# An fp32 graph-convolution kernel on one core: every fp32 transpose issued as two row halves, with groups, chunks and degrees regrouped around it

## The chip, the cores and the metric

The kernel runs on one core of one Trainium2 chip. The metric is the device time of one execution in microseconds (us). Instructions carry the line numbers of the kernel file, written L926 for line 926. TensorE is PE in the views, its weight loads are PEld, VectorE is DVE, ScalarE is ACT, GpSimd is POOL and the DMA-issuing SyncE is SP.

## The reference

```
Ws = 0.5 * (W + swapaxes(W, -1, -2))        # W = adj, 8 batches of 2048 x 2048, fp32
A  = sigmoid(U @ U.T)                       # U is 2048 x 16, the same for all batches
K  = Ws * A[None, :, :]
d  = rsqrt(maximum(K.sum(axis=-1), 1e-12))
K  = K * d[:, :, None] * d[:, None, :]
y  = w_scale * einsum('bnm,bmc->bnc', K, x) # x is 8 x 2048 x 64
out = layernorm(x + y)                      # over the last axis, eps 1e-5
```

All is fp32. K is symmetric, so only the upper half of its blocks has to be made.

## The kernel before, in words

**Tiles.** The 2048 x 2048 matrix is cut into 4 x 4 superblocks of 512 x 512. UNITS lists the ten upper ones (six off the diagonal, four on it). A unit is made in four chunks of 128 rows, so a batch has 40 chunks: 28 are 512 columns wide, and the diagonal ones also have four each of 384, 256 and 128 columns. S = (W + W.T) * A is kept in SBUF in `s_store`. The two units (0,1) and (2,3) have two places for it, the others one, which the next batch overwrites once the products that read it are done.

**Making a chunk.** SP loads a unit's block and its mirror block into `w_ring`, four slots of 1 MB, each filled by two DMAs of 512 KB. PE transposes the mirror block into a bank of the PSUM tensor `mirror` (`turn_mirror`, L926: up to four transposes of 128 x 128). DVE adds the natural block to it in PSUM (`add_mirror`, L616), then multiplies by A into `s_store` with a row sum on the side (`times_a`, L634, with its accumulator read). POOL adds the chunk to `colacc` for the column sums (L572). `mirror` has four banks, used in a ring over chunks, the two turned halves of y, the column sums and the degrees.

**Products.** x is scaled by the degrees into `x_scaled` (`scale_x`, L662). Each S block is used twice: as it lies ("natural", L981) and transposed ("back"): PE transposes its blocks into `turned` (`turn_back`, L968, one tile of 128 x 512 per bank), ACT copies them to SBUF (`copy_back`, L811), and PE multiplies (L986). A product's weights are 64 columns of x, and its output goes to one of two column halves of the array, called lanes here (`lane(J)`). An fp32 product is two weight loads and two matmul passes in the trace; an fp32 transpose is one load and one pass. The products of a batch are cut into 32 groups (`groups(STAGES)`); the transposes of group g+1 stand ahead of the products of group g.

**Degrees.** When all chunks of a batch are in, four products with a column of ones (`sum_columns`, L937) give the column sums in PSUM, ACT copies them (L800), PE turns them (L950), and DVE (`degrees`, L646 and on) and ACT (L804, the root) make d. DVE does this at the end of the batch, before the next batch's first chunk.

**Pipeline and order.** Step b makes the chunks of batch b, the products of batch p = b-1 and the layer norm of batch q = b-2. Steps 0 and 1 stand alone, steps 2 to 7 are a loop of three rounds of two, and steps 8 and 9 finish; step 8 has the products of the last batch alone. Step 0 also makes A: a chunk of logits is two bf16 matmuls (L901, L903) and a sigmoid on ACT. The order on PE is written by `tensor_order`, a planner that sets chunks and groups by assumed costs. The other engines have fixed places in the row of chunks or tiles (SCALE_Y_AT, MEAN_AT, COPY_SUMS_AT and so on). y of batch q is copied by ACT, turned by PE (`turn_y`, L960), scaled by DVE (L676) and normalised by POOL and DVE.

## Time and profile before

| what | value |
|---|---|
| median of 3 runs | 630.5 us (626.35 to 630.71) |
| the profiled execution's own time | 630.27 us |
| span of its trace | 628.5 us, 1.8 us less |
| mean granted TensorE clock | 0.944 of full |
| moved by DMA | 143.53 MB, 228 GB/s over the span |

The profile gives busy time by engine, by stretch of the span, and by group of instructions, the chain of waits, and a timeline in which neighbouring instructions of one line are merged. A matmul's shown duration contains the time its results need to leave the array, so matmuls overlap in the timeline. The pace of a stream is the distance between starts, not the duration.

### The profile page before, as it was taken

What the parts mean: (1) busy time and instruction counts of PE and PEld (TensorE: products, weight loads), DVE (VectorE), ACT (ScalarE), POOL (GpSimd) and SP (SyncE); (2) the same over time, 40 slices, a digit from 0 to 9 for tenths busy, and PEclk for the clock granted to TensorE, in tenths of its full rate; (3) what the DMA queues carried; (4) which work ended last, traced back from release to release, by engine and by line L of the source; (5) the groups of instructions that cost most, each with busy time, mean ns of one, the idle gap of its engine ahead of it and who ended that gap; (6) DMA issues with size and microseconds to landing.
All of it is one profiled execution on the core that took longest, in us unless ns stands there. A gap on an engine that the chain in (4) does not pass through costs nothing.

```text
span 628.5 us, 11868 instructions
## 1 busy us (share of the span) xinstructions
PE 597.7 (95%) x3558; PEld 322.2 (51%) x3558; DVE 417.7 (66%) x1103; ACT 189.0 (30%) x379; POOL 329.4 (52%) x296
## 2 busy tenths in 40 slices
PE   5999989999999999997999999997999999999993
PEld 4444445555555554654555564654556555545441
DVE  4666668675877488774877488674987488753122
ACT  4423322223222332222222332222222422224432
POOL 0455326552696458760696458761695368653100
PEclk9555599999999999998999999999999999999998
DMA  8788677974898859974899768976798679810100
GB/s 261 231 264 291 200 267 250 311 265 162 268 291 309 251 181 283 344 234 140 263 287 319 240 199 269 339 229 187 256 307 289 209 238 279 319 36 0 34 18 17
DMA packets 104972, 143.53 MB, mean 228 GB/s; under 512 B 39376, under 2 KB 39376, under 8 KB 104912
## 3 DMA queue, kind: packets, MB, share of 16 engines
q1 hardware_dynamic: 88208, 138.56, 67.7%
q10 hardware_dynamic: 16704, 4.20, 3.0%
q8 instruction: 35, 0.57, 0.3%
q14 instruction: 25, 0.20, 0.1%
HBM read 138.54 MB, written 4.19 MB: 227 GB/s over the span
## 4 chain that ended last, share of the span: by engine, by line
PE 86%; DMA 6%; DVE 4%; issue 3%; ACT 1%; SPq 0%; DVEq 0%
PE y L981 29%; PE mirror L926 24%; PE turned L968 16%; PE y L986 8%; DMA w_ring<-in_adj_dram 6%; PE mirror L960 2%; PE y L903 1%; PE mirror L937 1%; PE y L901 1%; PE turned L903 1%; DVE s_store L634 1%; DVE mirror L616 1%; PE turned L901 1%; PE mirror L950 1%; DMA res<-in_L_gnn_U_dram 1%
## 5 line engine op out<-in xcount | busy, mean ns | idle before, releaser
L572 POOL TENSOR_TENSOR colacc<-colacc,s_store 128x512 f32<-128x512 f32 (+3 forms) x221 | 235.5, 1066 | 101.1 <-DVE s_store L634 89.2
L616 DVE TENSOR_TENSOR mirror<-mirror,w_ring 128x512 f32<-128x512 f32 (+1 forms) x320 | 196.7, 616 | 99.1 <-PE mirror L926 91.0
L811 ACT ACTIVATE back<-turned 128x512 f32<-128x512 f32 (+3 forms) x288 | 144.5, 525 | 356.4 <-PE turned L968 355.6
L981 PE MATMUL y<-s_store,x_scaled 128*64 128x512 f32 (+3 forms) x640 | 219.1, 553 | 0.0
L926 PEld LDWEIGHTS mirror<-ident,w_ring 128*128 128x128 f32 x1088 | 126.1, 150 | 142.9 <-issue 73.7
L986 PE MATMUL y<-back,x_scaled 128*64 128x512 f32 (+3 forms) x576 | 199.3, 535 | 0.0
L926 PE MATMUL mirror<-ident,w_ring 128*128 128x128 f32 x1088 | 183.8, 301 | 12.6 <-issue 5.9
L634 DVE SCALAR_TENSOR_TENSOR s_store<-mirror,a_store 128x512 f32<-128x512 f32 (+1 forms) x320 | 191.6, 601 | 0.7 <-ACT a_store L781 0.7
L968 PE MATMUL turned<-ident,s_store 128*128 128x128 f32 x960 | 141.6, 276 | 0.5 <-issue 0.5
L968 PEld LDWEIGHTS turned<-ident,s_store 128*128 128x128 f32 x960 | 109.5, 141 | 34.5 <-ACT back L811 18.8
L563 POOL TENSOR_TENSOR colacc<-s_store 128x512 f32<-128x512 f32 (+1 forms) x32 | 36.4, 1138 | 123.3 <-DVE s_store L634 123.3
L981 PEld LDWEIGHTS y<-s_store,x_scaled 128*64 128x64 f32 x640 | 44.0, 135 | 38.6 <-issue 37.4
L986 PEld LDWEIGHTS y<-back,x_scaled 128*64 128x64 f32 x576 | 46.9, 135 | 23.0 <-issue 10.6
L517 POOL TENSOR_TENSOR res<-res,x_in 128x1024 f32<-128x1024 f32 x7 | 16.6, 2368 | 27.2 <-DVE res L676 27.2
L646 DVE TENSOR_TENSOR deg<-mirror,row_sum 128x16 f32<-128x16 f32 x8 | 1.4, 175 | 39.9 <-PE mirror L950 39.9
L634 DVE DVE_READ_ACCUMULATOR s_store<-mirror,a_store 128x1 f32 x320 | 26.5, 83 | 0.0
L702 DVE TENSOR_TENSOR w_ring<-mirror,d_scale 128x512 f32<-128x512 f32 x2 | 1.4, 692 | 30.0 <-PE mirror L960 30.0
L781 ACT ACTIVATE a_store<-y 128x512 f32<-128x512 f32 (+1 forms) x20 | 11.5, 577 | 20.5 <-PE y L903 20.5
L781 ACT ACTIVATE a_store<-turned 128x512 f32<-128x512 f32 (+2 forms) x20 | 9.8, 491 | 22.3 <-PE turned L903 22.2
L532 POOL TENSOR_TENSOR res<-res,rstd 128x1024 f32<-128x1024 f32 x7 | 13.3, 1904 | 6.0 <-ACT rstd L816 6.0
L525 POOL TENSOR_TENSOR res<-res,neg_mean 128x1024 f32<-128x1024 f32 x7 | 13.3, 1900 | 1.5 <-DVE neg_mean L685 1.5
L662 DVE TENSOR_TENSOR x_scaled<-x_in,d_half 128x512 f32<-128x512 f32 x16 | 10.3, 688 | 5.3 <-PE y L986 4.8
(70 smaller groups left out, 202.1 us busy)
## 6 DMA issues: line engine op xcount, KB each, us to landing
w_ring<-in_adj_dram SPq DMA_DIRECT2D x256, 512.0 KB, 6.1
x_in<-in_x_dram SPq DMA_DIRECT2D x8, 512.0 KB, 5.4
out_dram<-res ACTq DMA_DIRECT2D x7, 512.0 KB, 7.5
out_dram<-w_ring ACTq DMA_DIRECT2D x4, 128.0 KB, 2.1
res<-in_L_gnn_U_dram SPq DMA_DIRECT2D x1, 128.0 KB, 4.0
w_col<-in_L_gnn_w_scale_dram ACTq DMA_DIRECT2D x1, 0.5 KB, 3.1
```

The costliest lines, as they stand in the source:

```text
L517: pool.tensor_tensor(res[:, :, :], res[:, :, :], x_in[parity][:, :, :], ALU.add).then_inc(x_added, 1)
L525: pool.tensor_tensor(res[:, :, :], res[:, :, :], by_row(neg_mean), ALU.add).then_inc(centred, 1)
L563: pool.tensor_tensor(acc, chunk0[:, width0 - width:width0], chunk, ALU.add)\
L572: pool.tensor_tensor(acc, acc, chunk, ALU.add).then_inc(cols_added, 1)
L616: dve.tensor_tensor(bank, bank, w_blocks(m, k, first, KB), ALU.add).then_inc(summed, 1)
L634: dve.scalar_tensor_tensor(out=s_store[:, at:at + width], in0=mirror[:, mirror_bank(c), 0:width], scalar=1.0, in1=a_store[:, a0:a0 + width ...
L781: act.activation(a_store[:, a0:a0 + width], logit_bank(c)[:, 0:width], ACT.Sigmoid)\
L811: act.activation(back[:, n % BACK_SLOTS, 0:P * blocks], turned[:, n % BACK_BANKS, 0:P * blocks], ACT.Copy).then_inc(back_ready, 1)
L926: last = pe.transpose(mirror[:, mirror_bank(c), P * j - col0:P * j - col0 + P], w_blocks(m, j, k, k + 1), ident[:, :])
L968: last = pe.transpose(turned[:, n % BACK_BANKS, P * i:P * i + P], s_store[:, at:at + P], ident[:, :])
L981: pe.matmul(y[lane(J), J % 2, P * block0:SB], x_scaled[:, KB * I + k, :], s_store[:, at:at + SB - P * block0], start=first[J] == (g, "natu ...
L986: pe.matmul(y[lane(I), I % 2, 0:P * blocks], x_scaled[:, KB * J + k, :], back[:, n % BACK_SLOTS, 0:P * blocks], start=first[I] == (g, "back"),
```

## The change

- **Row halves.** Every fp32 transpose of a 128 x 128 block becomes two: rows 0 to 63 of the block with the upper quarter of the identity, and rows 64 to 127 with the lower one. Each has a weight load of 64 rows x 128 columns and a matmul of 64 columns, and the two halves write to two neighbouring PSUM banks. This holds for the mirror blocks, the back blocks, y and the column sums.
- **Pairs of chunks.** `mirror` is now two pairs of banks. `turn_pair` transposes two chunks at once (up to 16 halves), and DVE takes them as two adds and then two multiplications.
- **S in SBUF.** The add writes W + W.T to `s_store` and no longer to PSUM; the multiplication by A is done in place there. The pair of banks is free after the adds. The wait for the old products (`back_used`) moves from the multiplication to the add.
- **Groups of two tiles.** 16 groups in place of 32 (18 in place of 32 in the last step). The two tiles of a group lie side by side in the two `turned` banks, and both must be copied before the next group's transposes. The diagonal units' short tiles are joined, so a batch has 30 tiles in place of 36. A group's products are issued in two halves.
- **Order.** `tensor_order` now reads a table for each kind of step: m is a pair of chunks, t a group's transposes, g half a group's products, y both halves of y, s0 and s1 the column sums and their transpose, and a0 the first pair of the next batch.
- **Degrees.** Column sums go to `turned` and to a `back` slot. DVE makes the degrees after the adds of the next batch's second pair, and x_scaled after that pair's multiplications. `scale_y` is one operation over both banks.
- **Loop.** It covers steps 2 to 5 in two rounds; steps 6 and 7 are written out. A `sem_inc` on `turns_begun` follows the waits ahead of transposes inside the loop. The load of x waits for the residual of batch b-2.

```diff
-MIRROR_BANKS = 4
+MIRROR_PAIRS = 2
+H = P // 2
 def turn_mirror(b, c):          # now turn_pair(b, parity, m), for c in (2 * m, 2 * m + 1)
-    last = pe.transpose(mirror[:, mirror_bank(c), P * j - col0:P * j - col0 + P],
-                        w_blocks(m, j, k, k + 1), ident[:, :])
+    for h in range(2):
+        last = pe.transpose(banks[:, h, at:at + H], w_ring[row_half(h), load % W_SLOTS, j, P * k:P * k + P],
+                            ident[row_half(h), row_half(h)])
 def turn_back(...):             # now turn_group(p, parity, tiles)
-    last = pe.transpose(turned[:, n % BACK_BANKS, P * i:P * i + P], s_store[:, at:at + P], ident[:, :])
+    if tiles[0][0] == 0:
+        pe.wait_ge(deg_added, p + 1)
...
+    for h in range(2):
+        last = pe.transpose(turned[:, h, to:to + H], s_store[row_half(h), at:at + P],
+                            ident[row_half(h), row_half(h)])
 def add_mirror(...):
-    dve.tensor_tensor(bank, bank, w_blocks(m, k, first, KB), ALU.add).then_inc(summed, 1)
+    dve.tensor_tensor(row_halves(s_store[:, at:at + width]), mirrored_chunk(parity, c),
+                      row_halves(w_blocks(m, k, col0 // P, KB)), ALU.add).then_inc(summed, 1)
 def times_a(...):
-    dve.scalar_tensor_tensor(out=s_store[:, at:at + width], in0=mirror[:, mirror_bank(c), 0:width],
+    dve.scalar_tensor_tensor(out=chunk, in0=chunk,
 def step(b, parity):            # DVE
+    add_mirror(b, parity, 2 * m)
+    add_mirror(b, parity, 2 * m + 1)
+    if m == 0 and has(b, 2):
+        sum_rows(p)
+    if m == 1 and has(b, 2):
+        degrees(p)
+    times_a(b, parity, 2 * m)
+    times_a(b, parity, 2 * m + 1)
+    if m == 1 and has(b, 2):
+        scale_x(p, 1 - parity)
+        scale_y(q, parity)
 def all_steps(eng, step):
-    with eng.Fori(2, B - 1, 2) as b:
+    with eng.Fori(2, B - 3, 2) as b:
+ORDERS = {
...
+    "middle": """
+        m1 y0 m2 t0 t1 g0 g1 m3 t2 m4 g2 g3 t3 m5 g4 g5 m6 t4 g6 g7 m7 t5 g8 g9 t6 m8 g10 g11 m9 t7 g12 g13 m10
...
+        m19 t14 g26 a0 g27 t15 g28 g29 g30 s0 g31 s1""",
```

PE in the loop, at unit (0,2)'s products. A row "x8" is eight instructions in a row. Before, each group has four transposes and then two products that run in the two lanes:

```order
L926 MATMUL mirror<-ident,w_ring 128x128 x4
L968 MATMUL turned<-ident,s_store 128x128 x4
L981 MATMUL y<-s_store,x_scaled 64x512
L985 REGISTER_ALU
L986 MATMUL y<-back,x_scaled 64x512
```

Now two pairs of chunks or a pair and a group's two tiles stand together, and then four products:

```order
L976 MATMUL mirror<-ident,w_ring 128x64 x16
L1029 REGISTER_ALU
L1038 MATMUL turned<-ident,s_store 128x64 x16
L961 REGISTER_ALU
L969 ISA
L976 MATMUL mirror<-ident,w_ring 128x64 x16
L1046 MATMUL y<-s_store,x_scaled 64x512
L1053 REGISTER_ALU
L1054 MATMUL y<-back,x_scaled 64x512
L1046 MATMUL y<-s_store,x_scaled 64x512
L1054 MATMUL y<-back,x_scaled 64x512
```

The transposes have become twice as many with half the columns, and PE changes between transposes and products less often.

DVE at the change from one batch to the next. Before, the degrees close the batch, and the scaling of x opens the next:

```order
L634 SCALAR_TENSOR_TENSOR s_store,row_sums<-mirror,a_store 128x512 x2
L641 TENSOR_REDUCE row_sum<-row_sums 128x16
L646 TENSOR_TENSOR deg<-mirror,row_sum 128x16
L649 TENSOR_SCALAR deg_half<-deg 128x16
L651 RECIPROCAL deg_inv<-deg_half 128x16
L456 UNCONDITIONAL_BRANCH
L656 TENSOR_SCALAR d_half<-d 128x16
L658 ISA
L660 ISA
L662 TENSOR_TENSOR x_scaled<-x_in,d_half 128x2x256 x2
```

Now the same operations stand behind the next batch's first four adds:

```order
L661 TENSOR_TENSOR s_store<-mirror,w_ring 128x2x4x64 x2
L688 TENSOR_TENSOR deg<-turned,row_sum 128x16
L691 TENSOR_SCALAR deg_half<-deg 128x16
L693 RECIPROCAL deg_inv<-deg_half 128x16
L667 REGISTER_ALU
L674 SCALAR_TENSOR_TENSOR s_store,row_sums<-s_store,a_store 128x512
L667 REGISTER_ALU
L674 SCALAR_TENSOR_TENSOR s_store,row_sums<-s_store,a_store 128x512
L698 TENSOR_SCALAR d_half<-d 128x16
L700 ISA
L704 TENSOR_TENSOR x_scaled<-x_in,d_half 128x2x256 x2
```

The degrees have moved past the first pair and the adds of the second, and the scaling of x past all four multiplications.

## Rows read from the trace of the kernel before

**Rows 1.** Stretches: us; PE, PEld, DVE, ACT, POOL busy; PEclk; DMA share; GB/s.
```profile
12.07:78.59 66.52, 65.87 (x218) 31.44 (x216) 43.29 (x115) 22.38 (x41) 30.70 (x30) 0.55 0.79 255
83.44:147.12 63.68, 61.35 (x393) 34.58 (x393) 46.04 (x128) 18.12 (x36) 34.69 (x33) 1.00 0.82 271
...
215.26:282.98 67.72, 67.33 (x430) 37.22 (x428) 50.93 (x135) 19.87 (x42) 42.52 (x37) 1.00 0.83 265
282.98:355.77 72.79, 68.92 (x430) 38.75 (x428) 50.89 (x135) 19.94 (x41) 42.48 (x37) 0.98 0.78 245
...
562.97:628.46 65.49, 55.82 (x322) 25.72 (x320) 16.01 (x32) 23.37 (x49) 8.05 (x4) 0.95 0.11 24
```
**Rows 2.** Timeline of PE, 599 to 603 us: start, us, engine, line, operation.
```profile
599.69 0.66 PE L960 MATMUL mirror<-ident,y_t 128*128 128x128 f32 x4
600.19 0.60 PE L968 MATMUL turned<-ident,s_store 128*128 128x128 f32 x4
600.72 0.64 PE L981 MATMUL y<-s_store,x_scaled 128*64 128x512 f32 x1
600.72 0.64 PE L986 MATMUL y<-back,x_scaled 128*64 128x512 f32 x1
601.20 0.59 PE L981 MATMUL y<-s_store,x_scaled 128*64 128x512 f32 x1
...
602.05 0.59 PE L981 MATMUL y<-s_store,x_scaled 128*64 128x512 f32 x1
...
602.59 0.44 PE L968 MATMUL turned<-ident,s_store 128*128 128x128 f32 x2
```
**Rows 3.** Timeline of PE at the end of a loop round.
```profile
285.48 1.04 PE L968 MATMUL turned<-ident,s_store 128*128 128x128 f32 x8
286.45 1.08 PE L981 MATMUL y<-s_store,x_scaled 128*64 128x512 f32 x4
...
291.59 1.11 PE L926 MATMUL mirror<-ident,w_ring 128*128 128x128 f32 x4 [3.20 <-issue]
```
**Rows 4.** Groups by line and shape: count, busy us, mean ns, idle before.
```profile
L926 PE MATMUL mirror<-ident,w_ring 128*128 128x128 f32 x1088 | 183.8, 301 | 12.6 <-issue 5.9 <-DVE s_store L634 4.5 <-DMA w_ring<-in_adj_dram 2.1
L968 PE MATMUL turned<-ident,s_store 128*128 128x128 f32 x960 | 141.6, 276 | 0.5 <-issue 0.5
```
**Rows 5.** Timeline of the weight loads at a product and at the column sums.
```profile
282.98 0.16 PEld L937 LDWEIGHTS mirror<-colacc,ones 128*32 128x32 f32 x8 [0.81 <-issue]
...
295.87 0.13 PEld L981 LDWEIGHTS y<-s_store,x_scaled 128*64 128x64 f32 x1 [0.17 <-issue]
295.88 0.13 PEld L986 LDWEIGHTS y<-back,x_scaled 128*64 128x64 f32 x1
```
**Rows 6.** Timeline of DVE, around the change of batch at 290 us.
```profile
290.63 1.29 DVE L662 TENSOR_TENSOR x_scaled<-x_in,d_half 128x512 f32<-128x512 f32 x2 [0.24 <-DVE d_half L656]
...
295.05 0.68 DVE L634 SCALAR_TENSOR_TENSOR s_store<-mirror,a_store 128x512 f32<-128x512 f32 x1
295.66 0.08 DVE L634 DVE_READ_ACCUMULATOR s_store<-mirror,a_store 128x1 f32 x1
295.66 0.69 DVE L616 TENSOR_TENSOR mirror<-mirror,w_ring 128x512 f32<-128x512 f32 x1
296.26 0.68 DVE L634 SCALAR_TENSOR_TENSOR s_store<-mirror,a_store 128x512 f32<-128x512 f32 x1
```
**Rows 7.** Who waited for whom: us in total, times, longest.
```profile
DVE mirror L616 <- PE mirror L926: 91.0, 127, 2.5
...
DVE deg L646 <- PE mirror L950: 39.9, 8, 5.3
```
**Rows 8.** Timeline of PE in step 0.
```profile
50.60 1.11 PE L926 MATMUL mirror<-ident,w_ring 128*128 128x128 f32 x4
51.51 0.42 PE L901 MATMUL turned<-back 96*128 96x256 bf16 x1
```
**Rows 9.** Busy time by stretch, one with the DMA engines 92% busy.
```profile
188.00:198.00 10.00, 10.00 (x76) 6.18 (x75) 6.93 (x23) 2.69 (x7) 6.29 (x8) 1.00 0.92 338
```

More of the change, by code:

```diff
@@ new lines, in products_of @@
+def products_of(group):
+    natural, tiles = group
+    first = [("natural", *chunk) for chunk in natural]
+    second = [("back", n, piece, ends_tile) for n, piece, ends_tile in pieces_of(tiles)]
+    if first and len({J // 2 for _, J, _ in natural}) == 1:
+        products = [product for two in zip(first, second, strict=True) for product in two]
+    else:
+        if len(tiles) == 2 and len(second) == 4:
+            second = [second[i] for i in (0, 2, 1, 3)]
+        products = first + second
+    middle = 2 * ((len(products) + 3) // 4)
+    return products[:middle], products[middle:]
@@ L955, in turn_y @@
                 pe.wait_ge(y_copied, 2 * q + bank + 1)
-                if has(q, -2):
-                    pe.wait_ge(s_ready, (q + 2) * NC + ring_before("y", bank)[1] + 1)
+                if not isinstance(q, int):
+                    pe.sem_inc(turns_begun, 1)
+                banks = pair_banks(pair)
                 for k in range(KB):
-                    last = pe.transpose(mirror[:, Y_BANK[bank], P * k:P * k + P], y_t[:, bank, P * k:P * k + P], ident[:, :])
+                    for h in range(2):
+                        at = SB // 2 * bank + C * k
+                        last = pe.transpose(banks[:, h, at:at + C], y_t[row_half(h), bank, P * k:P * k + P],
+                                            ident[row_half(h), row_half(h)])
@@ new lines, in natural_product, with back_product @@
+            def natural_product(parity, ends, I, J, k):
+                at, block0 = S_AT[parity, I, J, k], first_block(I, J, k)
+                first, last = ends
+                pe.matmul(y[lane(J), J % 2, P * block0:SB], x_scaled[:, KB * I + k, :],
+                          s_store[:, at:at + SB - P * block0], start=first[J] == ("natural", I, J, k),
+                          stop=last[J] == ("natural", I, J, k))
+            def back_product(p, parity, ends, n, piece, ends_tile):
+                I, J, k, blocks, into = piece
+                first, last = ends
+                pe.wait_ge(back_ready, p * NB + n + 1)
+                product = pe.matmul(y[lane(I), I % 2, 0:P * blocks], x_scaled[:, KB * J + k, :],
+                                    back[:, back_slot(parity, n), into:into + P * blocks],
+                                    start=first[I] == ("back", I, J, k), stop=last[I] == ("back", I, J, k))
+                if ends_tile:
+                    product.then_inc(back_used, 1)
@@ new lines, in step @@
+                name = ("first" if not has(b, 1) else "second" if not has(b, 2) else "end" if not has(b, 0) else
+                        "last" if not has(b, -1) else "middle")
+                for kind, n in tensor_order(name):
+                    if kind == "m":
+                        turn_pair(b, parity, n)
+                        if not has(b, 1):
+                            if n == 0:
+                                pe.wait_ge(u_t_ready, 6)
+                            for c in range(LOGITS_AHEAD * (n > 0) + 2 * n, min(2 * n + 2 + LOGITS_AHEAD, NC)):
+                                logits(c)
+                    if kind == "a":
+                        turn_pair(b + 1, 1 - parity, n)
+                    if kind == "y":
+                        pe.wait_ge(summed, b * NC + 2 if has(b, 0) else B * NC)
+                        for bank in range(2):
+                            turn_y(q, ring_pair(parity, "y"), bank)
+                    if kind == "t":
+                        turn_group(p, 1 - parity, groups[n][1])
+                    if kind == "g":
+                        half_group(p, 1 - parity, n // 2, n % 2, groups)
+                    if kind == "h":
+                        turn_y(p, END_PAIR, 0)
+                    if kind == "s":
+                        if n == 0:
@@ L1039, in step @@
                             sum_columns(b)
[L1040 to L1041 removed]
+                        else:
+                            turn_column_sums(b, parity)
             all_steps(pe, step)
```

469 lines of the change are left out of this document (230 added, 239 removed).

## The prediction, made before the changed kernel had run

> **What bounds the kernel now.** I read the stretches first, cut where each batch's column sums begin [rows 1]. In a steady batch PE is busy 67.3 of 67.7 us, DVE 50.9, POOL 42.5, ACT 19.9, and the DMA engines 83%. So PE sets the pace from 83 us on. In step 0 it is busy 65.9 of 66.5 us at a mean granted clock of 0.55, mostly at the lower level of 1.2 GHz. The last stretch has PE 55.8 us busy and then a tail of some 9.7 us on DVE, ACT and the store.
>
> Busy time hides what PE does, so the starts in its timeline come next [rows 2, 3]. Eight transposes and the change to products take 0.97 us (285.48 to 286.45), four take 0.53 (600.19 to 600.72). So a transpose costs 0.11 us and leaving a row of them 0.09. The four of L960, behind products, take 0.50, which is 0.06 over four times 0.11. Product passes in the two lanes start together. Two passes take 0.85 (601.20 to 602.05), so 0.43 each. The first takes 0.48, and the last before transposes 0.54. A change between transposes and products thus costs about 0.15 us: some 0.10 for leaving the one and 0.05 for entering the other.
>
> The sum for a batch: transposes are (1088 + 960) / 8 = 256 [rows 4] and twelve of y and the column sums by the code; 268 times 0.11 is 29.5. Products cover 16,384 columns in each lane, so 32 times 512 in two passes of 0.43 = 27.5. Column sums are 0.9. The 32 groups make 64 changes, 9.6. Together 67.5, against 67.7 in the trace. I trust these terms.
>
> **Row halves.** Each of the 268 blocks becomes two loads and two matmuls of 64 columns. By the streaming alone a half is 0.055 us. If the two halves stream side by side, a block costs 0.055, the lower bound. If they follow each other with the loads hidden, it costs 0.11. If each half must also show its load (0.06, the excess of L960's first, [rows 2]), it costs 0.22, the upper bound. The trace has no row halves. The nearest rows are column halves: at 295.87 and 295.88 two loads start 0.01 us apart, at the column sums eight loads start and end within 0.16 [rows 5], and the matmuls of both lanes start at the same 600.72. So loads and passes on different parts of the array run side by side, and issue keeps up with four instructions per block. I take 0.057. That is 268 x 0.053 = 14.2 us less per batch.
>
> The Trainium skill speaks against this in "TensorE: Matmul & The Clock Gate", section "LDWEIGHTS (loading the stationary operand)": a load's time goes by its columns and not by its rows, P / 1.2 ns, so a half's load of 128 columns would take as long as a whole one, 107 ns as an estimate. By that rule the blocks would stay at 0.107 even side by side; no row here separates a load's own time from the matmul ahead of it. It is the first rival below.
>
> **Larger groups.** The new table for the loop has 43 runs of transposes, products and column sums, by counting the places where the kind changes, against 64 changes now. That is 21 x 0.15 = 3.2 us less. PE's work in a steady batch comes to 15.3 + 27.5 + 0.9 + 6.4 = 50.1 us.
>
> **DVE and the pairs.** A wide chunk takes DVE 1.21 us (295.05 to 296.26 [rows 6]), a pair 2.42. The same number of elements is added and multiplied, now with the sum written to SBUF. Operations there such as L662 take 0.69 like those in PSUM, so I cost the move at nothing. Bounds: a gain to 0.60 per operation is already in the pace, and a loss of 5% would be 2 us a batch. DVE's work stays 50.9 us [rows 1]. The cover that PE gave it is gone: the 91 us that L616 waited for PE [rows 7] shrink, and DVE becomes as near the bound as PE. ACT's copies (19.9 us) and POOL's adds (42.5) stay beside it.
>
> **Degrees in the next batch.** The wait of 39.9 us in eight batches [rows 7] leaves the end of DVE's row. But the chain from the turned column sums to x_scaled now runs through the second pair: m1 0.5, four semaphore steps 0.4, two adds 1.2, three small operations 0.6, two multiplications 1.2, the half scale 0.2 and one scaling 0.65, in all 4.8 us. PE has m1, y, m2, t0 and t1 in that time, 40 blocks or 2.3 us, so it idles 2.5. Behind the waiting product stands m3, for which DVE waits next. DVE in turn has the first pair (a0) early and then nothing until m1, which stands behind s1: some 4 us. PE needs 52.6 and DVE 55 us. I take 55 per batch, the longer, and nothing more for the sem_inc instructions, which PE's sequencer runs ahead of.
>
> **DMA.** A batch moves 265 x 67.7 = 17.9 MB. At 338 GB/s and 92% [rows 9] full load is 367, so 49 us; the free share is 17% now and would be some 10%. I cost it at nothing, but see the second rival. The wait for x_added on SP stands behind POOL's residual early in the batch, with four slots loaded ahead.
>
> **Step 0, step 1, the end, the loop.** Step 0 has 136 blocks at 0.21 us ((51.51 - 50.60 - 0.06) / 4, [rows 8]). Halved, they save some 13 us if the clock stays low. That makes 53; DMA's 0.79 x 66.5 = 52.5 us lets me take 55. Step 1: 260 blocks save 13.8 and 17 changes 2.6, which leaves 47.3, but its table puts the last pairs behind the last products, so DVE ends it: 46.0 busy, 3.2 before its first add, 1.3 for POOL's last one, 50.5. The last stretch: 136 blocks save 7.2, 28 runs in place of 64 save 5.4, the chain into it adds 2 and two groups whose transposes wait for copies add 1: 65.5 - 9.6 = 55.9. A loop round costs 3.2 us of idle PE [rows 3] and the stretch that has it is 5 us longer [rows 1]; now it happens once, for which I keep 4.
>
> **The sum.** 12.1 up to the first transpose, 55 for step 0, 4.9 for its column sums (78.59 to 83.44), 50.5 for step 1, 6 x 55 = 330, 4 for the loop, 55.9: 512.4 us of span. The profiled execution has 1.8 us outside its span, so 514. Its 630.27 lies 0.2 under the median of the runs, so no correction.
>
> **Rivals.**
> *Loads set the pace.* Loads of the two halves queue, or take as long as a pass does now, and a block stays at 0.11. Against it: the loads 0.01 us apart [rows 5]. For it: those have 64 columns and other columns of the array. PE's batch is 64.3, the chain into it is nearly covered (0.5): 64.8, three less than now. Six batches 18, step 1 2, the end 5, the loop 4: 630 - 29 = 601.
> *DVE or DMA hold the batch at 60 us.* For it: DVE at 51 of 55, a DMA share of 0.83 x 67.7 = 56 us at present rates, and two pairs of banks as the only play between PE and DVE. Against it: the queues reach 338 GB/s when asked. Six times 5 and 5 more in steps 0 and 1: 549.
> *Halves one after another with their loads in sight, 0.22 a block.* This is the slower side. For it: every change of the array's use in rows 2 shows 0.05 to 0.1 us, and a change from one row half to the other may be one too. A batch gets 29.5 - 3.2 = 26 us longer; seven of these, 15 in step 0, 9 at the end, less the loop's 4, give 832. It decides from 3.2 / 268 = 0.012 more per block, 0.122 us, if DVE stays hidden. Against it: column lanes show no such price inside a group.
>
> **How the numbers follow.** The forecast has 0.68, the DVE or DMA case 0.15, the loads case 0.10, the serial case 0.05, and 0.02 is left for an unnamed loss. The forecast's own spread is about 492 to 535: with PE's 52.6 as the batch it falls by 14, with a higher clock in step 0 by some 8 more, and each us per batch adds 6. With the second case the range is 490 to 585. Faster by over 1%, about what a measurement can tell from no change: 0.93. Within 1%: 0.01. Slower: 0.06.
>
> **What would show it.** Right: sixteen halves start to start in about 0.46 us; stretches of 53 to 57 us between column sums; DVE busy over 90% of them; one gap of 3 us at the loop. Wrong: eight blocks in 0.9 us (loads) or 1.7 (serial); DVE adds or multiplications over 0.65 us apart; waits of DVE for w_ring, or of PE for loads; a granted clock under 1.00 in steady batches.

## The result: slower by 3%, and the profile after

The changed kernel takes 648.5 us (median of 4 runs, 645.6 to 649.9). Beside it the kernel before takes 628.4 (4 runs, 621.8 to 630.7). The ratio is 1.033, with a 95% interval of 1.024 to 1.042. The forecast was 514, so it missed in size and in sign. The profiled execution took 647.6 us with a span of 645.8.

The first view is again the busy time by stretch, cut at the column sums, for the changed kernel. The columns are those of [rows 1].

```profile
72.20:134.30 62.10, 52.00 (x688) 27.52 (x688) 55.38 (x131) 17.83 (x32) 39.96 (x33) 0.95 0.81 277
...
208.30:283.00 74.70, 58.74 (x696) 31.07 (x696) 62.48 (x134) 18.56 (x35) 49.08 (x37) 0.86 0.71 238
```

A steady batch takes 74.7 us in the place of 67.7 [rows 1]. PE's busy time has fallen as meant, from 67.3 to 58.7. But DVE's has risen from 50.9 to 62.5 and POOL's from 42.5 to 49.1. The granted clock has gone from 1.00 to 0.86. No engine is busy all the time, so there are waits as well.

The next view gives the groups by line and shape of the changed kernel: count, busy us, mean ns, idle before.

```profile
L609 POOL TENSOR_TENSOR colacc<-colacc,s_store 128x512 f32<-128x512 f32 x141 | 216.1, 1532 | 51.7 <-DVE s_store L674 41.2
L674 DVE SCALAR_TENSOR_TENSOR s_store<-s_store,a_store 128x512 f32<-128x512 f32 x224 | 213.3, 982 | 1.1 <-ACT a_store L824 0.5
L661 DVE TENSOR_TENSOR s_store<-mirror,w_ring 128x512 f32<-128x512 f32 x224 | 144.8, 680 | 76.4 <-PE y L1054 62.1 <-PE mirror L976 13.2 <-DMA w_ring<-in_adj_dram 0.6
L704 DVE TENSOR_TENSOR x_scaled<-x_in,d_half 128x512 f32<-128x512 f32 x16 | 16.3, 1062 | 1.0 <-DVE d_half L698 0.8
```

The kernel before has these groups, for the same work:

```profile
L572 POOL TENSOR_TENSOR colacc<-colacc,s_store 128x512 f32<-128x512 f32 x141 | 179.4, 1272 | 47.5 <-DVE s_store L634 40.5
L634 DVE SCALAR_TENSOR_TENSOR s_store<-mirror,a_store 128x512 f32<-128x512 f32 x224 | 151.8, 680 | 0.7 <-ACT a_store L781 0.7
L662 DVE TENSOR_TENSOR x_scaled<-x_in,d_half 128x512 f32<-128x512 f32 x16 | 10.3, 688 | 5.3 <-PE y L986 4.8 <-DVE d_half L656 0.5
```

One operation over the chunks got slower on DVE: the multiplication, from 680 to 982 ns. The add has moved its output to SBUF and still reads one operand in PSUM. It takes 680 ns. What sets the multiplication apart is that both its inputs are now in SBUF. POOL's add over the same `s_store`, itself unchanged, went from 1272 to 1532 ns. So the two engines seem to hold each other up. The timelines of DVE and then POOL in the changed kernel show it directly. POOL's adds stand here one by one.

```profile
167.79 0.68 DVE L661 TENSOR_TENSOR s_store<-mirror,w_ring 128x512 f32<-128x512 f32 x1
168.39 1.18 DVE L674 SCALAR_TENSOR_TENSOR s_store<-s_store,a_store 128x512 f32<-128x512 f32 x1
...
169.50 2.37 DVE L674 SCALAR_TENSOR_TENSOR s_store<-s_store,a_store 128x512 f32<-128x512 f32 x1
...
173.00 0.68 DVE L674 SCALAR_TENSOR_TENSOR s_store<-s_store,a_store 128x512 f32<-128x512 f32 x1
```
```profile
166.67 2.35 POOL L562 TENSOR_TENSOR res<-res,neg_mean 128x1024 f32<-128x1024 f32 x1
169.20 2.12 POOL L565 TENSOR_TENSOR y_t<-res 128x1024 f32<-128x1024 f32 x1 [0.18 <-POOL res L562]
171.28 1.71 POOL L609 TENSOR_TENSOR colacc<-colacc,s_store 128x512 f32<-128x512 f32 x1
173.07 1.73 POOL L609 TENSOR_TENSOR colacc<-colacc,s_store 128x512 f32<-128x512 f32 x1
```

The add at 167.79 runs beside POOL's L562 and takes its 0.68 us. The multiplication at 168.39 ends 0.55 us after L562 does. The next one starts at 169.50, under POOL's L565, and ends at 171.87, again 0.55 us after POOL's instruction. It does not go slower so much as wait until POOL is through. The one at 173.00 starts just after POOL's add of 171.28 has ended, and takes 0.68. POOL pays in turn: its adds at 171.28 and 173.07 last 1.71 and 1.73 us, against 1.27 on average in the kernel before. This holds over the whole trace. Of the 224 multiplications over 128x512, 74 take 0.70 us or more, and every one of these ends 0.55 us after a POOL instruction does. None of the other 150 begins more than 0.13 us before the end of a POOL instruction then running.

The waits of the changed kernel come last: us in total, times, longest.

```profile
ACT rstd L860 <- DVE var_inv L731: 78.6, 6, 13.4
DVE s_store L661 <- PE y L1054: 62.1, 11, 6.4
PE turned L1038 <- ACT back L855: 48.6, 18, 8.3
...
PE turned L990 <- POOL colacc L609: 20.4, 8, 6.6
```

The first three belong together. ACT's root of the layer norm's variance stands at a fixed place among the copies (ROOT_AT = 13). DVE makes its input late, ACT waits up to 13.4 us, and the copies of turned blocks stand behind it. PE waits for those, and DVE then waits for the products that free the next place in `s_store`. Six of DVE's 11 waits are of this kind, 5.6 to 6.4 us each. The other five, 4.7 to 5.6 us, stand at the start of a batch, where its first pair waits for products of the batch before. The last row is POOL, late with the column sums.

The granted clock makes the chain behind the root longer. The stretch in which PE resumes work there is:

```profile
247.60:257.80 10.20, 5.37 (x38) 2.84 (x38) 3.83 (x7) 1.84 (x4) 7.11 (x5) 0.50 0.60 226
```

PE waited 5.2 us for a copy in it and then did its work at the lower level of 1.2 GHz, while DVE was busy for 3.8 of 10.2 us.

### The profile page after: what moved, and what is told of

It reads as the page before. It is cut to its first block, busy times and chain, and to the rows that moved or that the text cites. A ratio compares the mean times of both kernels' runs of the same rounds, so it can differ in the third digit from the quotient of the medians.

```text
span 645.8 us, 15557 instructions
## 1 busy us (share of the span) xinstructions
PE 513.0 (79%) x5702; PEld 267.2 (41%) x5702; DVE 503.7 (78%) x1096; ACT 177.7 (28%) x331; POOL 382.5 (59%) x296
## 4 chain that ended last, share of the span: by engine, by line
DVE 41%; PE 29%; issue 19%; POOL 5%; ACT 2%; DMA 2%; DVEq 1%; POOLq 0%; SPq 0%; ACTq 0%
DVE s_store L674 20%; DVE s_store L661 14%; PE y L1046 11%; POOL colacc L609 5%; PE turned L1038 4%; PE y L1054 4%; PE mirror L976 4%; PE turned L990 2%; DVE x_scaled L704 1%; DMA w_ring<-in_adj_dram 1%; ACT back L855 1%; DVE d_half L698 1%; DVE squares L727 1%; DVE sums L721 1%; PE turned L942 1%
## 5 line engine op out<-in xcount | busy, mean ns | idle before, releaser
L609 POOL TENSOR_TENSOR colacc<-colacc,s_store 128x512 f32<-128x512 f32 (+3 forms) x221 | 280.6, 1270 | 82.6 <-DVE s_store L674 66.0
L674 DVE SCALAR_TENSOR_TENSOR s_store<-s_store,a_store 128x512 f32<-128x512 f32 (+1 forms) x320 | 272.6, 887 | 1.1 <-ACT a_store L824 0.5
L661 DVE TENSOR_TENSOR s_store<-mirror,w_ring 128x512 f32<-128x512 f32 (+1 forms) x320 | 179.2, 600 | 76.4 <-PE y L1054 62.1
L855 ACT ACTIVATE back<-turned 128x512 f32<-128x512 f32 x240 | 131.8, 595 | 259.5 <-PE turned L1038 256.8
L976 PE MATMUL mirror<-ident,w_ring 64*128 64x64 f32 x2176 | 117.1, 246 | 40.4 <-DVE s_store L661 21.0
L976 PEld LDWEIGHTS mirror<-ident,w_ring 64*128 64x128 f32 x2176 | 95.4, 154 | 117.1 <-issue 76.5
L1038 PE MATMUL turned<-ident,s_store 64*128 64x64 f32 x1920 | 93.3, 241 | 50.1 <-ACT back L855 48.6
L1038 PEld LDWEIGHTS turned<-ident,s_store 64*128 64x128 f32 x1920 | 77.9, 152 | 93.6 <-issue 59.1
L600 POOL TENSOR_TENSOR colacc<-s_store 128x512 f32<-128x512 f32 (+1 forms) x32 | 36.5, 1139 | 124.9 <-DVE s_store L674 122.7
L1046 PEld LDWEIGHTS y<-s_store,x_scaled 128*64 128x64 f32 x640 | 54.8, 147 | 60.2 <-issue 49.7
L990 PE MATMUL turned<-colacc,ones 128*32 128x512 f32 x64 | 10.3, 716 | 20.4 <-POOL colacc L609 20.4
L674 DVE DVE_READ_ACCUMULATOR s_store<-s_store,a_store 128x1 f32 x320 | 24.9, 78 | 0.0
L860 ACT ACTIVATE rstd<-var_inv 128x16 f32<-128x16 f32 x7 | 1.5, 216 | 78.6 <-DVE var_inv L731 78.6
L554 POOL TENSOR_TENSOR res<-res,x_in 128x1024 f32<-128x1024 f32 x7 | 17.9, 2554 | 6.5 <-DVE res L715 6.5
L842 ACT ACTIVATE back<-turned 128x512 f32<-128x512 f32 x8 | 4.8, 597 | 54.5 <-PE turned L990 46.7
L569 POOL TENSOR_TENSOR res<-res,rstd 128x1024 f32<-128x1024 f32 x7 | 13.6, 1938 | 7.6 <-ACT rstd L860 7.6
L704 DVE TENSOR_TENSOR x_scaled<-x_in,d_half 128x512 f32<-128x512 f32 x16 | 16.3, 1062 | 1.0 <-DVE d_half L698 0.8
L562 POOL TENSOR_TENSOR res<-res,neg_mean 128x1024 f32<-128x1024 f32 x7 | 16.0, 2284 | 1.5 <-DVE neg_mean L723 1.5
```

The lines of the kernel that those rows point to most:

```text
L554: pool.tensor_tensor(res[:, :, :], res[:, :, :], x_in[parity][:, :, :], ALU.add).then_inc(x_added, 1)
L600: pool.tensor_tensor(acc, chunk0[:, width0 - width:width0], chunk, ALU.add)\
L609: pool.tensor_tensor(acc, acc, chunk, ALU.add).then_inc(cols_added, 1)
L661: dve.tensor_tensor(row_halves(s_store[:, at:at + width]), mirrored_chunk(parity, c), row_halves(w_blocks(m, k, col0 // P, KB)), ALU.add). ...
L674: dve.scalar_tensor_tensor(out=chunk, in0=chunk, scalar=1.0, in1=a_store[:, a0:a0 + width], op0=ALU.mult, op1=ALU.mult, accum_out=row_sums ...
L704: dve.tensor_tensor(half_rows(x_scaled[:, :, :], odd), half_rows(x_in[parity][:, :, :], odd), half(d_half, odd).rearrange("p l (k o) -> p ...
```

## The experiments

**The collision, from two sides.** The first run shrinks POOL's work in the changed kernel. It leaves out most of the column sums, so it is not the reference's output.

```diff
-  pool.tensor_tensor(acc, acc, chunk, ALU.add)
+  pool.tensor_tensor(acc[:, 0:16], acc[:, 0:16], chunk[:, 0:16], ALU.add)
```

> The changed kernel, with the running additions of the column sums on GpSimd (L609) done on 16 columns of each chunk only; most of the column sums is left out. Theory A (contention): the changed kernel's multiply has two operands in SBUF, and VectorE and GpSimd hold each other up while both run; with GpSimd nearly idle L674 falls from a mean of 982 ns to about 680, VectorE's busy time from 62.5 us a batch to about 52, the batch from 74.8 us to 55 to 60, the kernel from 648 us to 510 to 550. Theory B (the operand in SBUF is slow in itself, or VectorE is late only because of other waits): L674 stays near 980 ns and the kernel within 20 us of 648. Theory C (the late root of variance is the main loss): L674 falls, but the waits of ScalarE at L860 and the batch of over 70 us stay.

It took 594.4 us (593.7 to 594.5), 54 less than the changed kernel, and the batches 66 to 68 us, with one of 71.4. Its groups:

```profile
L674 DVE SCALAR_TENSOR_TENSOR s_store<-s_store,a_store 128x512 f32<-128x512 f32 x224 | 172.1, 799 | 1.1 <-ACT a_store L824 0.5
L609 POOL TENSOR_TENSOR colacc<-colacc,s_store 128x16 f32<-128x16 f32 x221 | 82.2, 372 | 168.1 <-DVE s_store L674 156.0 <-POOL colacc L609 0.5
```

The multiplication fell to 799 ns, not to 680. The 221 small additions are not what keeps it there. In this trace 34 of the 224 multiplications take 0.70 us or more, and each ends 0.55 us after one of POOL's wide instructions, which this run leaves as they were: the layer norm's (L554, L562, L565, L569) or the one that begins a sum (L600). None ends so after an L609. One of the 34 on DVE, and what POOL does there:

```profile
154.27 2.37 DVE L674 SCALAR_TENSOR_TENSOR s_store<-s_store,a_store 128x512 f32<-128x512 f32 x1
```
```profile
153.97 2.12 POOL L565 TENSOR_TENSOR y_t<-res 128x1024 f32<-128x1024 f32 x1 [0.18 <-POOL res L562]
```

DVE came down to 53.5 us in the stretch from 191.2 to 258.5, near the 52 expected. Theory A holds in its mechanism, but the kernel did not reach 550. ACT's wait at L860 was still 58.5 us. So theory C has a share. The run also took away most of PE's wait for the column sums (20.4 us in all before, 3.4 now), so not all of the 54 us is the multiplication's.

The second run goes from the other end. It takes the kernel before and changes one operand. It computes A times A in the place of the symmetric sum times A.

```diff
-  dve.scalar_tensor_tensor(out=s_store[...], in0=mirror[:, mirror_bank(c), 0:width], ..., in1=a_store[...])
+  dve.scalar_tensor_tensor(out=s_store[...], in0=a_store[:, a0:a0 + width], ..., in1=a_store[...])
```

> The kernel before, with one operand of the multiply L634 read from the stored adjacency in SBUF instead of from the sum in PSUM, so that both operands are in SBUF; it computes A times A in the place of the symmetric sum times A. Everything else (order, row halves, waits) is as before. Theory A (two SBUF operands collide with GpSimd): the mean of L634 for 128x512 goes from 680 ns to 850 to 1000, GpSimd's additions of chunks from 1272 ns to about 1500, and as VectorE has 16 to 17 us a batch to spare beside TensorE's 67 the time rises only by 0 to 20 us. Theory B (the rise in L674 came from row halves, from work in place, or from the new order): L634 stays at 680 ns and the time at 628.

It took 670.7 us (670.3 to 671.3), a ratio to the kernel before of 1.068 (1.060 to 1.075). Its groups:

```profile
L634 DVE SCALAR_TENSOR_TENSOR s_store<-a_store 128x512 f32<-128x512 f32 x224 | 233.7, 1046 | 0.7 <-ACT a_store L781 0.7
L572 POOL TENSOR_TENSOR colacc<-colacc,s_store 128x512 f32<-128x512 f32 x141 | 202.6, 1437 | 58.4 <-DVE s_store L634 54.0
L616 DVE TENSOR_TENSOR mirror<-mirror,w_ring 128x512 f32<-128x512 f32 x224 | 154.2, 691 | 35.8 <-PE mirror L926 35.7
```

Theory A is shown. With nothing else changed, no row halves and nothing in place, the multiplication goes from 680 to 1046 ns and POOL's add from 1272 to 1437. The add with one operand in PSUM stays at 691 (696 before). The size was under-estimated: 40 us more, not 0 to 20. I had counted DVE's free 17 us a batch as cover. But PE has to wait for DVE wherever the banks of `mirror` run out, whatever the sum over a batch: its waits at L926 for the multiplication went from 4.5 us [rows 4] to 31.5.

**The root's place.** In the changed kernel:

```diff
-ROOT_AT, STORE_AT = 13, 26
+ROOT_AT, STORE_AT = 17, 26
...
-  if n == ROOT_AT and has(b, 2):
+  if n == (ROOT_AT if has(b, 0) else 13) and has(b, 2):
```

> The changed kernel with ScalarE's root of variance moved four copies later in the batch (place 17 in the place of 13), except in the end step. Theory A (VectorE's lengthened work sets the batch, the root's wait is a symptom of it): ScalarE's wait at L860 goes from 78.6 us in all to under 10, TensorE's wait for the copy goes, but the batch stays at 70 to 75 us and the time falls by 5 to 25 us. Theory C (the root ahead of a copy is the main loss): 13 us a batch come back, 560 to 590 us.

It took 622.2 us (619.2 to 623.9), 26 us less than the changed kernel, one us outside what theory A gave. The wait of ACT at L860 is gone from the list of the long ones. The steady batches are 70 to 72.6 us, DVE busy 63.7 of 70.4. That is far from the 560 to 590 of theory C. So the root is a real second loss of about 4.3 us a batch. In the kernel before, where it stood at place 16 of 36 tiles, no such wait is seen. But it doesn't follow from the collision alone: with the multiplication back in PSUM ACT still waits 50.8 us there in all, and moving the root still pays (both below).

**The multiplication from PSUM again.** This puts the sum back in PSUM in the changed kernel. The multiplication must take the two banks of a pair one after the other, so it is two instructions of half the width for a chunk.

```diff
-  dve.tensor_tensor(row_halves(s_store[:, at:at + width]), mirrored_chunk(parity, c), ..., ALU.add)
+  dve.tensor_tensor(mirrored_chunk(parity, c), mirrored_chunk(parity, c), ..., ALU.add)
...
+  for h in range(2):
+      one = dve.scalar_tensor_tensor(out=row_halves(s_store[...])[:, h], in0=mirrored_chunk(parity, c)[:, h],
+                                     in1=row_halves(a_store[...])[:, h], ...)
```

> The changed kernel with the sum left in PSUM, in place, and the multiply reading it from there in two half-width instructions for a chunk (twice as many row sums); S comes to SBUF only as the product, and the ring of mirror banks is freed by the multiply, one step later than in the change. Row halves, groups of two, pairs and the order stay. Theory A (contention through two SBUF operands): no instruction of VectorE over chunks is lengthened, its busy time per batch goes from 62.5 us to about 54, the batch to 56 to 66 us, the kernel to 530 to 590 us. Theory B (row halves or the order are at fault): still over 620 us.

It took 597.6 us (596.5 to 599.2), ratio 0.951 (0.944 to 0.958). The output is the reference's. Its groups:

```profile
L609 POOL TENSOR_TENSOR colacc<-colacc,s_store 128x512 f32<-128x512 f32 x141 | 180.2, 1278 | 56.9 <-DVE s_store L671 46.9
L671 DVE SCALAR_TENSOR_TENSOR s_store<-mirror,a_store 128x256 f32<-128x256 f32 x448 | 163.1, 417 | 41.6 <-PE y L1054 40.9 <-DVE row_sum L680 0.4 <-ACT a_store L824 0.2
```

POOL's add is back at 1278 ns. A half multiplication takes 417 ns whatever POOL does: the longest of the 448 took 426. On DVE two of one chunk start 0.35 us apart:

```profile
175.01 0.43 DVE L671 SCALAR_TENSOR_TENSOR s_store<-mirror,a_store 128x256 f32<-128x256 f32 x1 [2.98 <-PE y L1054]
...
175.36 0.42 DVE L671 SCALAR_TENSOR_TENSOR s_store<-mirror,a_store 128x256 f32<-128x256 f32 x1
```

So a chunk's two halves take some 0.70 us, against 982 ns on average for the one in the changed kernel. DVE's busy time is 55 us a batch. The batch is 66 to 71 us and the kernel 598, both past the upper end of theory A (66 and 590) and under theory B's 620. With POOL as busy as in the kernel before, no multiplication is lengthened, so theory B is out as the cause of that. PE's wait for POOL's column sums is gone here too.

**Both mends together, and what is left.** The edits of e5_psum_root are those of e4_psum_mult and e3_root_late in one kernel. Those of e6_sliver_root are e1_pool_sliver's and e3_root_late's; it leaves out most of the column sums.

> Multiply from PSUM in two halves (as in the run e4_psum_mult) and the root of variance at place 17 (as in e3_root_late) together. Theory A+C: the two causes are separate, the contention gone gives 51 us (measured alone) and the root's wait of ScalarE, still 50.8 us in 6 places with the sum in PSUM, gives 6 to 9 us a batch more: the batch from 67 us to 58 to 61, the kernel 535 to 565 us. Rival: the root is hidden once the contention is gone, the kernel stays at 590 to 598 us.

> The changed kernel with GpSimd's running additions on 16 columns only (most of the column sums left out) and the root at place 17. Theory A+C: as above, the batch from 67.5 us to 57 to 60, the kernel 530 to 560 us; if the rival holds, 585 to 594 us.

They took 580.5 us (576.7 to 586.7, ratio 0.925, 0.918 to 0.932) and 565.5 (564.4 to 566.0). Both gained from the root, 17 and 29 us, so the rival (the root hidden) is out. The root's place is a loss of its own, with the collision or without. But both ended above what was expected: the batches are 61 to 67 us, not 57 to 61. The next runs ask why.

The order at the end of a batch was the first guess:

```diff
-  ... t15 g28 g29 g30 s0 g31 s1
+  ... t15 g28 g29 g30 g31 s0 s1
```

> As e5_psum_root, and in the middle batches the column sums s0 stand behind the half group g31, in the place of ahead of it. Theory D (at the batch's end TensorE waits for GpSimd's last sums with g31 behind them, and VectorE's first product waits for g31): 1 to 3 us a batch less than e5_psum_root, 6 to 18 us in all. Rival (with GpSimd in time, the order there costs nothing and the degrees come later): within 5 us of e5_psum_root, or up to 8 us slower.

It took 585.3 us (576.7 to 586.5), against 580.5 (576.7 to 586.7) for e5_psum_root: no difference that can be told. The rival holds.

The timeline of PE in e5_psum_root shows the start of a batch, and the stretches of 5 us the clock there.

```profile
196.24 0.72 PE L1019 MATMUL mirror<-ident,y_t 64*128 64x64 f32 x16 [0.79 <-DVE s_store L671]
199.34 0.85 PE L976 MATMUL mirror<-ident,w_ring 64*128 64x64 f32 x16 [2.38 <-DVE s_store L671]
...
202.31 1.11 PE L1038 MATMUL turned<-ident,s_store 64*128 64x64 f32 x16 [1.27 <-ACT back L855]
```
```profile
192.50:197.50 5.00, 3.67 (x54) 1.77 (x52) 2.84 (x12) 1.68 (x3) 1.27 (x1) 1.00 1.03 312
197.50:202.50 5.00, 1.89 (x36) 1.76 (x38) 4.76 (x14) 1.30 (x3) 2.54 (x2) 0.73 0.98 338
202.50:207.50 5.00, 5.00 (x44) 2.17 (x44) 3.78 (x12) 1.08 (x2) 1.14 (x1) 0.59 0.17 65
```

PE is idle for 0.8, 2.4 and 1.3 us. After that the granted clock averages 0.73 and 0.59, a mix of 1.2 and 2.4 GHz, though PE is busy all through the third stretch. A faster PE idles more, and then runs its next work at the lower level. The kernel before had 1.00 in a steady batch [rows 1]. Two runs act on this. The first moves useful work into the gap:

```diff
-  m1 y0 m2 t0 t1 g0 g1 ...
+  m1 y0 t0 m2 t1 g0 g1 ...
```

> As e5_psum_root, and in the middle batches and the last the first group turned back (t0, 16 blocks, about 1.0 us) stands ahead of the mirror pair m2 in the place of behind it. In e5_psum_root TensorE idles 2.4 to 2.9 us ahead of m2 and 1.2 to 1.4 us between t0 and t1 at each batch's start, and its granted clock is 0.5 for 5 to 10 us after it. Theory D (TensorE's idle time at the batch's start is work out of order, and the fall of the clock follows from it): t0 fills 1.0 us of the first gap and m2 the second, 2 to 5 us less a batch, 10 to 30 us in all, 550 to 570 us. Rival (VectorE's chain from m1 to the scaled x sets the start of the products, and TensorE's order only moves its idle time): 575 to 585 us.

(The 16 instructions of t0 are 8 blocks, where the expectation says 16.) It took 568.3 us (560.7 to 572.0), inside the 550 to 570 of theory D and 12 below e5_psum_root. At the same place in the batch PE's idle gaps are now 0.8, 0.6, 1.1 and 1.2 us, and the clock still falls:

```profile
200.00:205.00 5.00, 2.66 (x46) 1.99 (x44) 4.79 (x14) 2.39 (x5) 2.54 (x2) 0.74 0.97 331
205.00:210.00 5.00, 5.00 (x56) 2.98 (x52) 4.31 (x13) 0.20 (x1) 1.51 (x2) 0.58 0.10 37
```

The second adds work that computes nothing new:

```diff
+  for _ in range(5 if bank == 1 and fill else 1):
       for k in range(KB):
           for h in range(2):
               last = pe.transpose(banks[:, h, at:at + C], y_t[row_half(h), bank, P * k:P * k + P], ...)
```

> As e9_turn_first, and the turning of y's second bank at the batch's start is done five times in the place of once, to the same place: 32 transposes more, 1.6 us of work that computes nothing new, in a stretch where TensorE idles 2.4 us. Theory E (an idle TensorE of 2 to 4 us is what lowers its clock from 2.4 to 1.2 GHz for 5 to 10 us, and that costs more than the idle time): the granted clock stays at 1.0 over the batch's start and the kernel is 10 to 25 us faster than e9_turn_first. Rival (the clock falls anyway, or the work at the lower clock is hidden behind VectorE): no faster than e9_turn_first, or up to 10 us slower.

It took 559.4 us (554.5 to 570.1), 9 less than e9_turn_first by the medians, just short of the 10 to 25 expected. The ranges of the two overlap, so that gain is likely but not shown. The kernel before took 627.5 us beside them (11 runs, 611.7 to 633.2), and every run of both is far below its fastest (572.0 at most). At the same place in the batch, PE's timeline and the stretches of e10_fill are:

```profile
192.25 1.73 PE L1020 MATMUL mirror<-ident,y_t 64*128 64x64 f32 x48 [0.79 <-DVE s_store L671]
...
195.35 0.74 PE L976 MATMUL mirror<-ident,w_ring 64*128 64x64 f32 x16 [0.86 <-DVE s_store L671]
```
```profile
193.50:198.50 5.00, 2.83 (x67) 2.41 (x64) 4.76 (x14) 2.39 (x5) 2.54 (x2) 1.00 0.91 300
198.50:203.50 5.00, 3.63 (x58) 2.37 (x56) 5.00 (x15) 1.09 (x2) 1.13 (x1) 1.00 0.53 187
```

The same gap now holds 48 row halves in the place of 16 (1.0 us more, not the 1.6 that I had reckoned). The gaps at this place are 0.8, 0.9 and 1.3 us, and the clock stays at its upper level. For the clock theory E is borne out: the mean granted clock of a whole execution is 0.922 to 0.933 in the six runs of e10_fill and 0.891 to 0.906 in the six of e9_turn_first. At some later batches it still falls for a while. For the time only the medians speak.

**The row halves alone.** This run is e5_psum_root with whole transposes of the mirror and back blocks (256 a batch, where the expectation says 248), in the same order. The multiplication, still from PSUM, is one instruction a chunk again, as a chunk lies in one bank.

```diff
-  for h in range(2):
-      last = pe.transpose(banks[:, h, at:at + H], w_ring[row_half(h), ..., P * k:P * k + P], ident[row_half(h), row_half(h)])
+  last = pe.transpose(banks[:, c % 2, at:at + P], w_ring[:, ..., P * k:P * k + P], ident[:, :])
```

> As e5_psum_root, but every transpose of a mirror block and of a block turned back is one of 128 rows and 128 columns into one bank, as before the change; order, pairs, groups of two tiles and the place of the root stay, and the multiply is one instruction a chunk again. It prices the row halves alone: 248 blocks a batch (136 mirror, 120 turned back, less what the first batch lacks) at about 0.11 us in the place of 0.063. Theory of the prediction: TensorE's work rises by 12 to 14 us a batch to 64 to 66 and sets the batch, the kernel 595 to 625 us. Rival (TensorE isn't what bounds e5_psum_root): within 10 us of e5_psum_root.

It took 638.8 us (634.0 to 648.2), ratio 1.017 (1.010 to 1.024): the direction of the theory, and more than the 595 to 625 it gave. The rival is out. Its stretch from 503.5 to 572.3 us:

```profile
503.50:572.30 68.80, 65.22 (x438) 38.31 (x436) 51.04 (x132) 18.41 (x35) 43.10 (x37) 0.98 0.65 210
```

PE is busy 65.2 of 68.8 us and the batch is about as long as before the change. DVE, at 51 us a batch, has less to do than in e5_psum_root. So the row halves give 58 us in this order, and the new order without them gives nothing.

**The two corners.** The last two kernels have all the mends of e10_fill but not the multiplication from PSUM. In the second POOL's additions are on 16 columns, so most of the column sums are left out.

> The changed kernel (the sum written to S in SBUF, both operands of the multiply in SBUF) with the three mends that e10_fill has beside the PSUM multiply: the root at place 17, t0 ahead of m2, y's second bank turned five times. Theory A (the collision of VectorE with GpSimd is a cost of its own, whatever the order and the clock): VectorE's busy time stays at 62 to 64 us a batch and sets it at 66 to 70, the kernel 590 to 615 us, 30 to 55 above e10_fill's 559. Rival (the order and the clock were the loss, and the collision is hidden once they are mended): within 10 us of e10_fill.

> The same with GpSimd's running additions on 16 columns only, so with most of the column sums left out. It is the nearest to what the prediction assumed: VectorE at its old durations, TensorE with row halves and its clock up. Theory A: the batch at 57 to 60 us, the kernel 530 to 550 us, near the prediction's 514 but above it, since the waits for loads and VectorE's chain at the batch's start remain. Rival (something else bounds the batch at 61 us): at or above e10_fill's 559.

The first took 625.0 us (621.2 to 626.5), ratio 0.998 (0.995 to 1.002). That is 66 above e10_fill, and 10 past the range of theory A. DVE is the reason, in its stretch from 419.3 to 489.6:

```profile
419.30:489.60 70.30, 59.13 (x730) 31.20 (x731) 64.39 (x134) 18.42 (x35) 50.30 (x37) 0.90 0.76 255
```

Against e3_root_late (622.2) the order and the filling gave nothing, as DVE holds the batch. The second took 558.3 us (556.1 to 567.5), no faster than e10_fill, so here the rival holds. In its stretch from 184.4 to 244.8, its waits and its groups one reads:

```profile
184.40:244.80 60.40, 54.40 (x730) 29.33 (x728) 54.50 (x134) 18.63 (x35) 23.75 (x37) 1.00 0.89 295
```
```profile
DVE s_store L661 <- PE y L1055: 28.3, 6, 5.6
```
```profile
L674 DVE SCALAR_TENSOR_TENSOR s_store<-s_store,a_store 128x512 f32<-128x512 f32 x224 | 180.5, 836 | 1.1 <-ACT a_store L824 0.5
```

The expectation took DVE to be back at its old durations, and it is not: the layer norm's instructions on POOL still hold the multiplication up, to 836 ns. DVE is busy 54.5 of 60.4 us, and once a batch it waits some 5 us for the last products of the batch before, which free the place in `s_store`. Together they make the batch. I did not try to break this ring.

## Why the prediction was wrong, step by step

**The step that failed** is in "DVE and the pairs": "Operations there such as L662 take 0.69 like those in PSUM, so I cost the move at nothing", with 5% as the bound of a loss. The wide multiplications went from 680 to 982 ns, 28 of them a batch (224 in eight): 8.5 us. The narrower ones added 3.0: four each of 384, 256 and 128 columns, by 81, 252 and 414 ns. Together they are the rise of DVE from 50.9 to 62.5 us. The prediction had "DVE adds or multiplications over 0.65 us apart" among its signs of being wrong.

The forecast had a span of 512.4 us and the measured one is 645.8, so 133 are missing. The six steady batches have 116 of them (449.6 us against 334, the loop's 4 included), step 1 has 11.6 and the last stretch 6.0:

```profile
134.30:583.90 449.60, 354.32 (x4164) 186.87 (x4165) 375.09 (x802) 111.00 (x210) 296.97 (x222) 0.86 0.69 231
```

In the six batches DVE was busy for 375.1 us against 305.4 forecast, 70 more, and stood idle for 74.5 against 28, 46 more. The first is the collision. The second is waits, those behind the root and those of the first pair, both below.

The row I took was true and told nothing, because of when it was. L662 has both inputs in SBUF, but its two instructions ran from 290.63 to 291.92 [rows 6]. POOL's timeline of the kernel before has there:

```profile
279.77 2.62 POOL L572 TENSOR_TENSOR colacc<-colacc,s_store 128x512 f32<-128x512 f32 x2 [0.32 <-DVE s_store L634]
297.03 1.28 POOL L563 TENSOR_TENSOR colacc<-s_store 128x512 f32<-128x512 f32 x1 [14.64 <-DVE s_store L634]
```

POOL was idle for 14.6 us around it. In the changed kernel the same scaling (L704) falls beside POOL and takes 1062 ns on average. The rule stands in the Trainium skill, "SBUF — State Buffer", section "SBUF: two separate sides": VectorE and GpSimd share one pair of ports, and a VectorE instruction with two SBUF inputs and a GpSimd instruction that reads SBUF exclude each other for their whole length. This case agrees: 2.37 us for a multiplication under POOL's L565, 0.68 for one that began between two of POOL's adds, and never more than 692 ns in the kernel before, where one input is in PSUM. I had weighed no page on this edit. By that rule a stretch where POOL is busy 42 of 55 us would have been suspect.

**The rivals.** "DVE or DMA hold the batch at 60 us" named the engine, at 549 us. With the collision in, a batch took 75, of which DVE was busy for 62.5. None of the rivals was slower for this reason, and the slow side I did name, serial halves, did not occur.

**Row halves** were right. Sixteen halves and the change to the next row take 0.51 to 0.55 us in the changed kernel's timeline of PE, against the 0.97 of eight blocks before:

```profile
299.55 0.72 PE L976 MATMUL mirror<-ident,w_ring 64*128 64x64 f32 x16
300.10 0.68 PE L1038 MATMUL turned<-ident,s_store 64*128 64x64 f32 x16
300.61 0.68 PE L976 MATMUL mirror<-ident,w_ring 64*128 64x64 f32 x16
301.22 0.64 PE L1046 MATMUL y<-s_store,x_scaled 128*64 128x512 f32 x1
```

The run at 300.10 has 0.51 to the next start, 0.064 us a block with the change, near the 0.057 taken; the one before products has 0.61. The first rival, loads that set the pace at 0.11, is out. The load rule of the Trainium skill, "TensorE: Matmul & The Clock Gate", section "LDWEIGHTS (loading the stationary operand)", would have made it 0.107, as an estimate; the pace in this trace does not agree. Whole transposes in e8_whole cost 58 us.

**PE's work** of 50.1 us a batch left out the clock. It was measured at 58.7 in the changed kernel, where the granted clock is 0.86, and at 54.4 in e12_sliver_fill with the clock at 1.00, 1.0 us of filling included (1.73 for 48 halves against 0.72 for 16, above). I had named "a granted clock under 1.00 in steady batches" as a sign of error, but gave it no price. Nearly the same holds for the chain at the start of a batch: I gave 2.5 us of idle PE, and e5_psum_root shows 0.8 and 2.4, then 1.3 more, and the lower clock behind them, which the forecast did not have.

**ACT and POOL "stay beside it"** was wrong. ACT's root in its fixed place was given no term, and it cost 26 us (e3_root_late), and still 17 with the multiplication back in PSUM (e5_psum_root). Why DVE's part of the layer norm comes late for it even then stays open.

**Step 0** came out close, 53.6 us against 55, but in part by luck:

```profile
12.10:65.70 53.60, 47.51 (x361) 24.60 (x360) 51.72 (x118) 22.34 (x41) 36.57 (x30) 0.63 0.89 308
```

The forecast had PE or DMA set it, and DVE was busy for 51.7 of its 53.6 us. **Step 1** was 62.1 us against 50.5, and the **last stretch** 61.9 against 55.9. In step 1 DVE was busy 55.4 us, 9.4 more than before [rows 1], and nothing but the collision lengthens its instructions there. For the last stretch no run tells the parts of the 6 us.

**DVE "has the first pair (a0) early"** did not come true. The adds of that pair wait for the products before: 4.7 to 5.6 us at five batch starts in the changed kernel, 5.2 to 5.6 at five in e12_sliver_fill. The forecast had some 4 us of idle DVE there, but behind that pair and not ahead of it.

**Why 558 and not 514** even in e12_sliver_fill, the kernel nearest to the assumptions? Its span is 554.3 us, 42 above the forecast's. The six batches have 36 of these:

```profile
124.50:494.40 369.90, 330.42 (x4356) 178.01 (x4359) 327.34 (x805) 111.00 (x210) 144.89 (x222) 0.96 0.86 284
```

DVE was busy for 327.3 us against 305.4 forecast. These 22 us are what is left of the collision, with the multiplication at 836 ns. It stood idle for 42.6 against 28, and most of that is the wait of the first pair. The last stretch was 4 us longer than forecast.

Put together: from the changed kernel's 648.5, the root gives 26 back and the multiplication from PSUM 51, the two together 68. Order and filling give 21 more by the medians, to 559.4. That version computes the reference in full and beats both kernels, by about 11% against the one before, by its median.

## What to carry to other kernels

When an operand moves between PSUM and SBUF, look at what the neighbouring engine does while the instruction runs, and take its duration from a row where that engine is busy. A price read in a quiet stretch holds only there. When an engine that set the pace is made faster, price its new idle time twice, once as waiting and once as work at the lower clock, and look at every fixed place in an in-order queue that was set for the old pace. Here the row halves were worth 58 us in the new order, and one operand's place cost 51 us in the changed kernel and 66 in the last one.

## What was not expected of the hardware

- A VectorE multiplication over 128x512 with both inputs in SBUF took up to 2.84 us beside a busy GpSimd, and each of the 74 lengthened ones ended 0.55 us after a GpSimd instruction. With one input in PSUM it took 680 ns on average and 692 at the most in a kernel where GpSimd was about as busy.
- GpSimd pays too: its add over 128x512 went from 1272 to 1532 ns. What counts is how long one of its instructions lasts: 221 additions on 16 columns brought no multiplication to 0.70 us, while the layer norm's, of about 2 us each, kept the mean at 799 ns in the place of 680.
- Idle gaps of 0.8, 0.6, 1.1 and 1.2 us on TensorE were followed by stretches at 0.74 and 0.58 of the clock. With 32 more transposes of no use put there, the gaps were 0.8, 0.9 and 1.3 us and the same place ran at 1.00. The kernel was faster by its median, though not clear of the noise.
